# Adaptive-LayerNorm attention and mixture of experts: another order for the strips and halves of a head on VectorE and ScalarE, and four low halves on GpSimd

**Profiler page.** The page is one execution under the profiler, slowest core; times in us unless marked ns, Lnnn a source line. Parts: engine busy times, 40 slices in busy tenths (PEclk is TensorE's granted clock), DMA queues, the critical chain, the costliest instruction groups (busy, mean ns, idle before and its releaser), DMA issues. The chain is left out here.

```text
span 1465.1 us, 29331 instructions
## 1 busy us (share of the span) xinstructions
PE 1320.1 (90%) x9791; PEld 904.8 (62%) x9791; DVE 1258.8 (86%) x2874; ACT 802.8 (55%) x2213; POOL 910.8 (62%) x1108
## 2 busy tenths in 40 slices
PE   2779999999999999999999999999999469999960
PEld 0346666666666666666666666666666347888840
DVE  5888789899989989998999899898886566999967
ACT  3248636843882586368538834873685544444420
POOL 1465458657856774787479567747875555456555
PEclk7899999999999999999999999999999789999985
DMA  6350131124103310411241033004231614344437
GB/s 241 101 158 1 26 85 37 34 59 101 45 5 98 77 34 16 116 44 34 50 105 31 24 94 80 26 9 116 51 121 64 191 62 117 100 127 130 124 113 265
DMA packets 78654, 121.30 MB, mean 83 GB/s; under 512 B 11711, under 2 KB 49730, under 8 KB 77388
## 3 DMA queue, kind: packets, MB, share of 16 engines
q1 hardware_dynamic: 66604, 96.18, 24.2%
q0 software_dynamic: 7680, 19.06, 3.8%
q10 hardware_dynamic: 4224, 4.19, 0.8%
HBM read 49.96 MB, written 29.57 MB: 54 GB/s over the span
## 5 line engine op out<-in xcount | busy, mean ns | idle before, releaser
L563 POOL TENSOR_TENSOR pr<-pr,rinv 128x512 f32<-128x512 f32 (+3 forms) x512 | 368.9, 750 | 182.2 <-DVE rinv L979 182.2
L553 POOL TENSOR_TENSOR rot<-rot,rt 128x512 f32<-128x512 f32 x160 | 208.8, 1310 | 190.2 <-DMA rt<-rot 189.4
L725 ACT ACTIVATE pr<-ps,negm 128x512 f32<-128x512 f32 (+3 forms) x512 | 270.8, 548 | 49.3 <-DVE negm L974 49.2
L732 ACT ACTIVATE pt_hi<-ps 128x512 f16<-128x512 f32 (+1 forms) x384 | 175.1, 530 | 101.4 <-PE ps L1429 100.3
L711 ACT CAST qk_hi<-rot 128x512 f16<-128x512 f32 x160 | 99.5, 622 | 233.8 <-POOL rot L553 233.7
L974 DVE TENSOR_REDUCE negm<-ps 128x1 f32<-128x512 f32 (+3 forms) x512 | 222.7, 481 | 0.0
L985 DVE SCALAR_TENSOR_TENSOR pt_lo<-ps,pt_hi 128x512 f16<-128x512 f32 (+1 forms) x384 | 215.4, 594 | 7.6 <-ACT pt_hi L732 4.9
L956 DVE TENSOR_TENSOR rot<-ps,ropes 128x1024 f32<-128x1024 f32 x160 | 194.6, 1221 | 27.3 <-PE ps L1327 20.6
L1429 PE MATMUL ps<-ident,pr 128*128 128x128 f32 x1280 | 164.1, 275 | 8.2 <-DVE pt_lo L985 7.4
L1325 PE MATMUL ps<-qk_hi 128*128 128x512 f16 (+3 forms) x512 | 154.9, 303 | 12.2 <-ACT pr L725 10.1
L1325 PE MATMUL ps<-pt_hi,v_hi 128*128 128x512 f16 (+3 forms) x512 | 154.2, 301 | 0.2 <-DVE run L1130 0.2
(11 more groups left out here) (206 smaller groups left out, 3103.1 us busy)
## 6 DMA issues: line engine op xcount, KB each, us to landing
rt<-rot SPq DMA_DIRECT2D x320, 128.0 KB, 2.3
xt<-expert_in SPq DMA_DIRECT2D x80, 130.0 KB, 2.1
yk<-results SPq DMA_DIRECT2D x16, 512.0 KB, 6.6
stage<-w_t SPq DMA_DIRECT2D x4, 1408.0 KB
expert_in<-hm_b SPq DMA_DIRECT2D x8, 512.0 KB, 5.4
xt<-expert_in SPq DMA_DIRECT2D x32, 128.0 KB, 2.4
out<-yo ACTq DMA_DIRECT2D x8, 512.0 KB, 5.3
rows_b<-mod_rows SPq DMA_DIRECT2D x8, 384.0 KB, 3.9
```

Of the source, the lines that this page charges most:

```text
L553: nc.gpsimd.tensor_tensor(rt1[:, r, :], rt1[:, r, :], rt2[:, r, :], ALU.subtract).then_inc(qk_rotated, 1)
L563: last = nc.gpsimd.tensor_tensor(p, p, rinv[:, slot, i:i + 1].to_broadcast([128, w]), ALU.mult)
L725: nc.scalar.activation(pr[:, slot, P_AT[i]:P_AT[i] + w], ps[:, bank, col:col + w], ACT.Exp, bias=negm[:, slot, i:i + 1], accum_out=rsum[:, ...
L732: nc.scalar.activation(pt_hi[:, h % 2, at:at + w], ps[:, bank, 0:w], ACT.Copy, scale=PSCALE).then_inc(probs_t_hi, 1)
```

**Timings so far.**

| what | value |
|---|---|
| time, median of 3 | 1461.56 us (1459.78 to 1464.06) |
| the profiled execution's own time, and its span | 1466.69 us, 1465.1 us |
| mean granted TensorE clock | 0.958 |
| PE, DVE, ACT, POOL busy | 1320.1, 1258.8, 802.8, 910.8 us |
| TensorE matmuls and weight loads at L1325 that waited for ScalarE's exponentials (L725) | 10.1 us in 30 waits, 52.5 us in 178 |
| ScalarE's copies of transposed probabilities (L732) that waited for TensorE | 100.3 us in 90 waits |
| VectorE's low half of a finished head (L990) that waited for ScalarE's high half (L737) | 72.0 us in 113 waits |
| GpSimd's normalisation (L563) that waited for VectorE's reciprocal (L979) | 182.2 us in 84 waits |
| VectorE's low half of a rotated chunk (L961) | 160 instructions, 911 ns mean |
| GpSimd's sum of a rotated chunk (L553), 128x512 float32 | 160 instructions, 1310 ns mean |
| ten transposes of a head in the chain that ended last (L1429) | 1.10 us |
| four exponentials of 128x15 for the router in that chain (L750) | 1.14 us |

**Reference program.**

```python
h = layernorm(x) * (1 + ca) + sa
q, k, v = rope(h @ Wq.T), rope(h @ Wk.T), h @ Wv.T        # 16, 4 and 4 heads of 128
scores = einsum('bhqd,bhkd->bhqk', q, k) * scale           # masked above the diagonal
attn = softmax(scores)
x = x + ga * (einsum('bhqk,bhkd->bhqd', attn, v) @ Wo.T)
h = layernorm(x) * (1 + cb) + sb
y = sum over the top 2 of 15 experts of weight * swiglu(h), plus one shared expert
x = x + gb * y
```

**Patch.** ScalarE's order in a round was: all three parts of head h+1's transposed probabilities, exponentials of strips 3, 0, 2, high half of head h, exponentials of strip 1. It becomes: exponentials of strip 3, parts 0 and 1, exponentials of strips 0, 2, 1, part 2, high half of head h. VectorE's round becomes: reciprocal for head h+2, maximum of strip 3 of head h+3, low half of head h-1, part 2 of head h, maxima of strips 0, 2, 1, the work between heads of h-1, parts 0 and 1 of head h+1. VectorE's four low halves of chunks 16 to 19, in heads 1, 2, 3 and 7, become GpSimd's, in heads 5 to 8. TensorE's program is unchanged.

```diff
--- before.py
+++ after.py
@@ -316,7 +316,7 @@
         V_AT = {6: 0, 8: 1, 10: 2, 12: 3}
         S_AT = {11: 0, 14: 1, 17: 2}
         LN1_FIRST, LN1_REST = {6: 0, 7: 1, 9: 2, 12: 3}, {8: 0, 10: 1, 13: 2, 15: 3}
-        ROT_AT = {1: 16, 2: 17, 3: 18, 7: 19}
+        ROT_AT = {5: 16, 6: 17, 7: 18, 8: 19}
         UNITS = []
         for n in range(6, NQK):
             UNITS.append((n, None))
@@ -552,6 +552,13 @@
                 pool.wait_ge(swapped[r], ((b * NQK + n) // RSLOTS + 1) * 32)
                 nc.gpsimd.tensor_tensor(rt1[:, r, :], rt1[:, r, :], rt2[:, r, :], ALU.subtract).then_inc(qk_rotated, 1)
 
+            def rot_lo(b, n):
+
+                pool.wait_ge(qk_hi_set, b * NQK + n + 1)
+                pool.wait_ge(qk_lo_set, b * NQK + n)
+                nc.gpsimd.tensor_tensor(qk_lo[:, n, :], rt1[:, n % RSLOTS, :], qk_hi[:, n, :],
+                                        ALU.subtract).then_inc(qk_lo_set, 1)
+
             def normalise(b, h):
 
                 slot = h % GRP
@@ -613,6 +620,8 @@
                             end_scatter(b - 2)
                         if h in (2, 3):
                             modulate(b - 1, h - 2)
+                    if h in ROT_AT:
+                        rot_lo(b, ROT_AT[h])
                     if b + 1 < B:
                         if h > NH - NKV:
                             rope_sum(b + 1, h - (NH - NKV + 1))
@@ -726,8 +735,9 @@
                                          bias=negm[:, slot, i:i + 1],
                                          accum_out=rsum[:, slot, i:i + 1]).then_inc(exp_done, 1)
 
-            def transposed_p(b, h):
-                for n, (bank, at, w) in enumerate(PT_EVAC):
+            def transposed_p(b, h, parts=range(PTB)):
+                for n in parts:
+                    bank, at, w = PT_EVAC[n]
                     act.wait_ge(probs_transposed, (b * NH + h) * PTB + (n + 1))
                     nc.scalar.activation(pt_hi[:, h % 2, at:at + w], ps[:, bank, 0:w], ACT.Copy,
                                          scale=PSCALE).then_inc(probs_t_hi, 1)
@@ -763,17 +773,19 @@
             def attention(b):
 
                 for h in range(NH):
+                    if h + AHEAD < NH:
+                        exps(b, h + AHEAD, STRIPS[:1])
                     if h + 1 < NH:
-                        transposed_p(b, h + 1)
+                        transposed_p(b, h + 1, (0, 1))
                     if b > 0 and h in (LN2_AT, LN2_AT + 1):
                         rows_hi(ln2_n(b - 1), h - LN2_AT)
                     if b + 1 < B and h in (LN1_AT, LN1_AT + 1):
                         rows_hi(ln1_n(b + 1), h - LN1_AT)
                     if h + AHEAD < NH:
-                        exps(b, h + AHEAD, STRIPS[:3])
+                        exps(b, h + AHEAD, STRIPS[1:])
+                    if h + 1 < NH:
+                        transposed_p(b, h + 1, (2,))
                     head_hi(b, h)
-                    if h + AHEAD < NH:
-                        exps(b, h + AHEAD, STRIPS[3:])
                     if b > 0 and h in (1, 2):
                         normalise(b - 1, 2 * h - 2)
                         normalise(b - 1, 2 * h - 1)
@@ -1030,26 +1042,9 @@
             def attention(b):
 
                 before, after = b > 0, b + 1 < B
-                for h in range(NH):
-                    if h + AHEAD < NH:
-                        maxima(b, h + AHEAD, STRIPS[:3])
-                    if h + 1 < NH:
-                        transposed_p(b, h + 1, (0, 1))
-                    if before and h in (LN2_AT, LN2_AT + 1):
-                        rows_lo(ln2_n(b - 1), h - LN2_AT)
-                    if after and h in (LN1_AT, LN1_AT + 1):
-                        rows_lo(ln1_n(b + 1), h - LN1_AT)
-                    if h + AHEAD < NH:
-                        maxima(b, h + AHEAD, STRIPS[3:])
-                    if h + 1 < NH:
-                        transposed_p(b, h + 1, (2,))
-                    head_lo(b, h)
-                    if h + AHEAD < NH:
-                        inverse(b, h + AHEAD)
+                def between_heads(h):
+
                     if before:
-                        if h == 0:
-                            dve.wait_ge(x_updated, 2 * b)
-                            statistics(ln2_s(b - 1), (b - 1) * TT)
                         if h == LN2_AT + 2:
                             router_logits(b - 1)
                         if h == COUNT_AT - 5:
@@ -1068,11 +1063,33 @@
                             router_rows(b - 1)
                         if h == COUNT_AT + 2:
                             router_idxs(b - 1)
-                    if h in ROT_AT:
-                        rot_lo(b, ROT_AT[h])
                     if after:
                         if h > NH - NKV:
                             rot_products(b + 1, h - (NH - NKV + 1))
+
+                for h in range(NH):
+                    if 0 < h and h + AHEAD <= NH:
+                        inverse(b, h + AHEAD - 1)
+                    if h + AHEAD < NH:
+                        maxima(b, h + AHEAD, STRIPS[:1])
+                    if h > 0:
+                        head_lo(b, h - 1)
+                        transposed_p(b, h, (2,))
+                    if h + AHEAD < NH:
+                        maxima(b, h + AHEAD, STRIPS[1:])
+                    if h > 0:
+                        between_heads(h - 1)
+                    elif before:
+                        dve.wait_ge(x_updated, 2 * b)
+                        statistics(ln2_s(b - 1), (b - 1) * TT)
+                    if h + 1 < NH:
+                        transposed_p(b, h + 1, (0, 1))
+                    if before and h in (LN2_AT, LN2_AT + 1):
+                        rows_lo(ln2_n(b - 1), h - LN2_AT)
+                    if after and h in (LN1_AT, LN1_AT + 1):
+                        rows_lo(ln1_n(b + 1), h - LN1_AT)
+                head_lo(b, NH - 1)
+                between_heads(NH - 1)
 
             def router_logits(b):
                 dve.wait_ge(logits_ready, b + 1)
```

**Outcome.** About level: a run takes 0.24% less time than it did.

The changed kernel takes 1457.24 us (median of 17 runs, 1454.26 to 1461.02) against 1461.38 us for the kernel before (17 runs, 1457.72 to 1464.06). The ratio is 0.9976, 95% interval 0.9966 to 0.9985: faster by about 3.5 us. The forecast was 24 us.

The account below looks back on a forecast made before the run. A ring of TensorE and ScalarE was taken to set the attention stage's pace. Some 3 us in seven batches and 5 in the first gave 26 us, less 2 for small stalls: 1461.6 - 24 = 1438 us, range 1420 to 1455.

Parts of the forecast that it names:

- A ring of TensorE and ScalarE sets the pace, and strip 3's exponentials leave it: Attention stage: strip 3's exponentials move into ScalarE's idle 1.09 us; twelve rounds fall from 63.6 to about 56.5 us.
- Four low halves leave VectorE; on GpSimd they take about 1.3 us, in rounds where it has over 2 us free: Attention stage: four low halves, 0.9 us each on VectorE, move to GpSimd at about 1.3 us each, within its free time.
- Some 3 us in seven batches: Gain left of 7 us a batch at most: some 3 us in seven batches, 5 in the first, 26 us less.
- 2 us of small stalls: Whole kernel: 2 us of the 26 us gain given back to small stalls, leaving 24 us.
- The first three rounds stay tied to GpSimd and ScalarE's extra work: Attention stage, first three rounds of a batch: still tied to that work, so the full 7 us is not counted.
- The way to the other side: VectorE's order holds TensorE 0.5 us beyond gains in 12 rounds of 8 batches: about 1510 us; a tenth: 1466; slower 0.08.

**Why the prediction was wrong: the half meant as a relief cost more than half of what the order won.**

The forecast was 1438 us, the time 1457.24 us (before: 1461.38 us). The main cause of the small gain is the move of four low halves to GpSimd: it took back most of what the new order won. With the new order of VectorE and ScalarE alone the kernel takes 1450.49 us, 0.9906 of the time before (0.9873 to 0.9940), and with the move added 0.9976 (0.9966 to 0.9985); with the move to GpSimd alone, under the old order, it takes 1470.26 us, 1.0052 of it (1.0038 to 1.0066). So the move cost some 10 us beside the new order, half of the 20 us that are missing. The other half is missing from the order itself, which won 13.8 us where 24 were forecast for the whole: its new waits for VectorE were counted at 2 us for the whole kernel.

- **"A ring of TensorE and ScalarE sets the pace, and strip 3's exponentials leave it"**: right. In the first batch, which has neither the router nor the second LayerNorm, the rounds fell from 4.98 to 4.58 us, where TensorE's own work had been added up to 4.5, and the batch by 5.3 us (4.4 in its rounds), where 5 had been counted. The gap before the next scores closed from 0.20 to 0.06 us. ScalarE's wait for the transposes fell from 100.3 to 16.2 us in all.
- **"Four low halves leave VectorE; on GpSimd they take about 1.3 us, in rounds where it has over 2 us free"**: this step failed. The move was priced at nothing on the other side. They take 1.16 us and the room is there, but room is not the question. The last low half of the last batch releases the load of the expert weights, and ScalarE has the exponentials behind the weight in its order: it reached the weight in head 9 before the load, stood 4.75 us, and the round took 11.40 us instead of 6.21. With that one low half a head earlier in the last batch alone the kernel takes 1452.04 us (0.9929 of the time before), with all four a head earlier 1447.80 us (0.9896). The same move also set GpSimd beside VectorE's router product in head 8, which took 0.97 us instead of 0.22 and held a later interval at 5.69 us instead of 5.02 in six batches. Nor was the relief worth much: with the low halves back on VectorE one interval of a batch is longer, 5.37 us against 5.02.
- **"Some 3 us in seven batches", less "2 us of small stalls" in the whole kernel**: the first was about right, the second failed. In a middle batch the intervals that fell sum to 3.0 us, but others rose by 1.6 us, so 1.3 us were left in each of six batches, and in the last 5.2 us were lost. Of the 1.6 us, 0.22 stand in the interval of 5.69 us just named (5.47 before), 0.25 in the first round (below), and 1.16 in two intervals in which TensorE waits for the router's logits and for the marks of the chosen experts, which VectorE now reaches one head later. With that work put at the end of VectorE's round these two intervals fell from 5.34 to 4.58 and from 5.27 to 4.50 us, 1.5 us in a batch. They did not all stay won: 0.43 us came back in an earlier interval and 1.18 in the projection stage of five of six batches. In the last batch the later of the two is 7.76 us against 6.33 before, and 5.12 with the work at the end.
- **"The first three rounds stay tied to GpSimd and ScalarE's extra work"**: right in kind. The second of these three intervals stays (5.54, now 5.50 us) and the third falls from 5.29 to 4.74, but the first rises from 5.05 to 5.30, and of the next two one stays at 5.27 and one falls from 5.56 to 5.31. In the first round ScalarE's copies are now behind strip 3's exponentials and so behind VectorE's maximum: ScalarE stood 2.12 us for it at 899.19 us and began the copies 2.1 us after head 1's transposes began, where it had been 0.7. ScalarE's own record explains 5.27: it runs from 912.43 to 919.32 us without a pause, LayerNorm and rotated chunks among its work.
- **The way to the other side**, part 2 of the probabilities behind the previous head's low half and parts 0 and 1 behind router work: the mechanism was real (TensorE waited 0.70 us for part 2 at head 2's transposes and 0.45 at head 11's in the batch looked at), but at two heads of a batch, not at twelve.

ScalarE's timeline of the changed kernel where its own work sets the round:

```profile
912.69 0.62 ACT L747 ACTIVATE qk_hi<-ps 128x512 f16<-128x512 f32 x1
913.17 1.12 ACT L754 ACTIVATE xn<-xs,shift,rstd 128x256 f32<-128x256 f32 x2
914.15 0.64 ACT L720 CAST qk_hi<-rot 128x512 f16<-128x512 f32 x1
914.66 0.72 ACT L734 ACTIVATE pr<-ps,negm 128x512 f32<-128x512 f32 x1
915.34 1.11 ACT L742 ACTIVATE pt_hi<-ps 128x512 f16<-128x512 f32 x2
```

From one round's copies (910.13) to the next (915.34) are 5.21 us, all of it work.

The same engine in the first round, where it stood for VectorE's maximum:

```profile
899.19 0.69 ACT L734 ACTIVATE pr<-ps,negm 128x512 f32<-128x512 f32 x1 [2.12 <-DVE negm L986]
...
899.87 1.07 ACT L742 ACTIVATE pt_hi<-ps 128x512 f16<-128x512 f32 x2
```

In the last batch's long round the stand and the lower clock behind it can be told apart. With all four low halves a head earlier that round takes 5.48 us instead of 11.40. Of the 5.92 us between them, 3.97 are the stand of TensorE, 0.68 a longer run of the ten transposes (TensorE waited 0.46 us within them for a low half), and 1.27 the head's scores, which took 4.02 us instead of 2.75 (1089.22 to 1093.24 us, with the granted clock at 0.50), though the wait within them was shorter, 0.25 us instead of 0.72.

What stays open: why an interval is 5.37 us instead of 5.02 with the low halves on VectorE, and the exact cost of the move beside the new order. By the ratios it is some 10 us, and their two intervals allow 4 to 16; the two traces differ by 8.2.

**What to carry to other kernels.**

Before an instruction moves to another engine, list every waiter on the count that it adds to, the DMA queue's among them, and find the earliest one in the batch that differs (here the last); a free slot of the right length says nothing of that. Before an instruction is put ahead of others in an engine's order, ask what it waits for itself, as the others now wait for that too. Work laid between stages should be placed by when its reader needs it, not behind whatever is nearest: two intervals were each 0.77 us longer for where in VectorE's round the router steps stood. Try the halves of a change apart: one half here was worth 13.8 us, the other cost 8 by itself and some 10 on top of the first.

**What the runs showed of the hardware.**

A small VectorE product of two operands in SBUF takes far longer while GpSimd runs a product: 128x60 took 0.97 us instead of 0.22, ending at 946.78 where GpSimd ended at 946.71; another, beside GpSimd's sum from 964.53 to 965.86, took 1.29 us instead of 0.21 and ended at 965.95. In both cases it ended within 0.1 us of GpSimd's end, so it looks as if it waited rather than ran slowly. The Trainium skill says so in "SBUF — State Buffer", section "Who interferes with whom": a VectorE instruction with two SBUF inputs contends with a GpSimd instruction that reads SBUF, and the one that comes second is blocked until the other is done. The traces of these runs agree with it, the other way round too: in a batch where VectorE's product started 0.05 us before GpSimd's sum it took 0.21 us.

TensorE's granted clock was 1.00 (2.4 GHz) in the stretches from 1000 to 1086 us of the changed kernel. In the last batch it fell while TensorE stood from 1085.4 to 1089.2 us (0.78 in that stretch), was 0.50 (1.2 GHz) from 1089.2 to 1093.2 us, with products of 512 columns 0.42 us apart against 0.21, and 1.00 again in the stretch from 1098 to 1104 us.
